# Swapped key order in half of the head pairs: six turnings for eight, a mixing without the empty quarter, and an embedding sum behind a copy

## The chip, the cores and the metric

One core of one Trainium2 chip runs the whole program in one launch. The metric is the device time in microseconds (us), the median of several executions. TensorE (PE in the rows; PEld is its weight load), VectorE (DVE), ScalarE (ACT) and GpSimd (POOL) each run their own list of instructions in order and meet at semaphores. TensorE writes to PSUM, of which the kernel uses eight banks of 128 partitions x 512 float32.

## The reference

```python
# x: 128 sequences of 128 token codes
h = embed(x)                                       # position + nesting + segment, then a matrix W
h = h + attention(layernorm(h))                    # 8 heads of 64, causal within the 128 tokens
h = h + moe(layernorm(h))                          # 8 experts, the best 2 of each token
...
q, k, v = einsum(h, wq) + bq, einsum(h, wk) + bk, einsum(h, wv) + bv
logits  = einsum('bqhd,bkhd->bhqk', q / 8, k);  logits = where(k <= q, logits, -1e10)
out     = einsum('bhqk,bkhd->bqhd', softmax(logits), v);  out = einsum(out, wo) + bo
```

## The kernel before

**Stages.** The attention runs over 16 octets of 8 sequences; a loop holds octets 2 to 14, octets 0, 1 and 15 are written out. Behind it comes the experts' stage (from about 932 us on), which the diff leaves as it is. `octet_steps` writes one list of steps, and each engine goes through the same list and issues its own part of each step. So the order within an engine is the order of this list.

**A step.** Step k of an octet (k = 0 to 7, n = k mod 4) holds, for TensorE in this order: the scores of sequence k; one third of the projections of a later group of four sequences (`query`, `value`, `key`, in three float32r products each: high x high, high x low, low x high); one small extra by n (embedding, router's embedding, `normT`, ranks); the turning of the softmax of sequence k-1 (`probsT`); the output projection of sequence k-2 (`project`); and the mixing of sequence k-1 with its values (`mix`). ScalarE takes the results of `query`, `value` and `key` out of PSUM (`qT`, `v`, `kT`), at n = 2 rounds the turned input (`xT_hi`), takes out one half of the turned softmax (`probsT`), does the first half of the exponentials, takes out the mixing (`mixedT`), and does the second half. VectorE masks the scores, scales one half of the softmax of k-1, takes the maxima, does at n = 0 the embedding sum, takes out the other half of the turned softmax, adds the projection to the residual, and then does the rest of its extras (n = 0: the statistics of the norm; n = 1: the norm and the router's top; n = 2: `xT_lo`, the router's choice and statistics; n = 3: the next one-hot table and the router's norm). GpSimd scales the other half of the softmax, adds the residual, and sends rows away.

**Half of the causal square.** The 128 queries of a sequence stand in two halves of 64. High queries see 128 keys, low ones 64. For a half e (even or odd head of a pair) the scores of four pairs are packed into 384 columns: `slots` 0 and 1 are 128 keys of the high queries, slots 2 and 3 are 64 keys of the low ones; the partitions hold two pairs. Turning takes one product per slot, so four per half and eight per sequence, into a bank of 512 columns whose upper right quarter is zeroed once (`s_psz`). The mixing is then one product per head, 128 keys x 64 values with 128 query columns, in which the low queries multiply the zeros of that quarter:

```python
for pair in range(PAIRS):
    for e in range(2):
        head = 2 * pair + e
        T.matmul(ps[e * HD:(e + 1) * HD, MIX, pair * S:(pair + 1) * S], v[gp][:, j, head * HD:(head + 1) * HD],
                 probsT[:, e * PAIRS + pair], start=True, stop=True)
```

In the trace one such float32 product stands as two MATMUL rows, so a mixing has 16.

**Waits that matter here.** The mixing waits for both copies of the turned softmax (`pTa_ready` of ScalarE, `pTb_ready` of VectorE). `mixedT` waits for `mix_full`. The small extra on TensorE writes into the bank of `value` and waits until ScalarE has taken `v` out (`v_ready`). VectorE's embedding sum (line 862) waits for `embed_full` and for GpSimd's residual sum of an earlier group (`residual_ready`, line 575).

## Time and profile before

| | |
|---|---|
| median of 3 runs | 1366.65 us (1365.79 to 1367.94) |
| the profiled execution: time, span | 1370.74 us, 1368.9 us |
| busy over the span: PE, PEld, DVE, ACT, POOL | 1223.6, 1064.3, 1119.8, 985.9, 870.4 us |
| one octet of the loop in the middle of the run | 53.79 us |
| mean granted TensorE clock | 0.974 |

Busy time is the time in which an engine had an instruction running. Products on TensorE overlap one another, so its pace is read from the starts of its rows, not from their durations. Line numbers are those of the kernel before.

### The profile page before, as it was taken

What the parts mean: (1) busy time and instruction counts of PE and PEld (TensorE: products, weight loads), DVE (VectorE), ACT (ScalarE), POOL (GpSimd) and SP (SyncE); (2) the same over time, 40 slices, a digit from 0 to 9 for tenths busy, and PEclk for the clock granted to TensorE, in tenths of its full rate; (3) what the DMA queues carried; (4) which work ended last, traced back from release to release, by engine and by line L of the source; (5) the groups of instructions that cost most, each with busy time, mean ns of one, the idle gap of its engine ahead of it and who ended that gap; (6) DMA issues with size and microseconds to landing.
All of it is one profiled execution on the core that took longest, in us unless ns stands there. A gap on an engine that the chain in (4) does not pass through costs nothing.

```text
span 1368.9 us, 45769 instructions
## 1 busy us (share of the span) xinstructions
PE 1223.6 (89%) x12992; PEld 1064.3 (78%) x12993; DVE 1119.8 (82%) x4107; ACT 985.9 (72%) x3346; POOL 870.4 (64%) x1171
## 2 busy tenths in 40 slices
PE   5899999999999999999999999753999997999996
PEld 4777777777777777777777778643999997998995
DVE  6678888888888888888888888766888885887885
ACT  2888888898898888888888889642455554455553
POOL 5235766666676566666666766645667665676775
PEclk9999999999999999999999999976999999999998
DMA  5240111110111011111110110116899997999994
GB/s 178 95 167 30 44 45 33 49 51 33 37 51 45 33 41 47 45 33 49 44 40 33 52 47 31 56 55 218 291 337 333 335 331 270 304 334 331 338 342 167
DMA packets 95041, 184.62 MB, mean 135 GB/s; under 512 B 18236, under 2 KB 42500, under 8 KB 94852
## 3 DMA queue, kind: packets, MB, share of 16 engines
q1 hardware_dynamic: 54404, 63.45, 15.5%
q10 hardware_dynamic: 20736, 75.80, 14.8%
q0 software_dynamic: 19840, 44.62, 9.2%
q8 instruction: 30, 0.49, 0.2%
q14 instruction: 31, 0.25, 0.1%
HBM read 46.45 MB, written 53.18 MB: 73 GB/s over the span
## 4 chain that ended last, share of the span: by engine, by line
PE 30%; issue 20%; ACT 13%; DVE 13%; DMA 10%; POOL 10%; SPq 2%; POOLq 1%; DVEq 0%; ACTq 0%
ACT probs L721 8%; PE ps L1293 6%; PE ps L1306 5%; DMA v<-xs 3%; PE ps L1181 3%; POOL residual L575 3%; ACT v L713 3%; PE ps L1281 3%; PE ps L1276 3%; PE ps L1183 2%; PE ps L1182 2%; PE ps L1346 2%; DMA kT<-xs 2%; ACT qT L704 2%; DVE probsT L908 1%
## 5 line engine op out<-in xcount | busy, mean ns | idle before, releaser
L721 ACT ACTIVATE probs<-masked,neg_max 128x128 f32<-128x128 f32 (+1 forms) x1024 | 371.1, 367 | 5.4 <-DVE neg_max L903 5.3
L600 POOL DMA_INDIRECT xs<-normed,row x256 | 256.7, 1003 | 79.6 <-issue 72.1
L559 POOL TENSOR_TENSOR probs<-probs,inv_sums 128x384 f32<-128x384 f32 x120 | 99.9, 832 | 162.6 <-DVE inv_sums L850 161.8
L1181 PE MATMUL ps<-xT_hi,w_now 128*128 128x256 f32 x576 | 179.2, 311 | 19.6 <-issue 10.1
L721 ACT ACTIVATION_READ_ACCUMULATOR probs<-masked,neg_max 128x1 f32 x1024 | 194.8, 190 | 0.0
L680 ACT ACTIVATE masked<-ps,w_now 128x256 f32<-128x256 f32 x288 | 121.0, 471 | 72.9 <-PE ps L1183 66.7
L1293 PE MATMUL ps<-probsT,v 128*64 128x128 f32 x2048 | 143.1, 282 | 27.2 <-DVE probsT L908 25.7
L1100 DVE SCALAR_TENSOR_TENSOR probsT<-ps,w_now,masked 128x256 f32<-128x256 f32 x288 | 126.0, 479 | 46.5 <-PE ps L1183 33.0
L1182 PE MATMUL ps<-xT_lo,w_now 128*128 128x256 f32 x576 | 163.2, 283 | 0.0
L1183 PE MATMUL ps<-xT_hi,w_now 128*128 128x256 f32 x576 | 163.1, 283 | 0.0
L1346 PE MATMUL ps<-w,probsT 128*128 x1152 | 153.0, 276 | 3.5 <-DVE probsT L1100 3.1
L1293 PEld LDWEIGHTS ps<-probsT,v 128*64 128x64 f32 x2048 | 114.5, 139 | 46.7 <-issue 37.4
L1346 PEld LDWEIGHTS ps<-w,probsT 128*128 128x128 f32 x1152 | 141.8, 193 | 4.2 <-issue 4.2
L1306 PE MATMUL ps<-w_o,mixedT 128*128 128x136 f32 x1024 | 143.3, 284 | 0.8 <-ACT mixedT L741 0.8
L636 POOL DMA_INDIRECT xs<-probs,v x108 | 104.2, 965 | 54.6 <-issue 28.2
L636 POOL DMA_INDIRECT out_h<-probs,v x108 | 104.1, 964 | 53.7 <-issue 29.7
L898 DVE TENSOR_TENSOR masked<-ps,causal 128x768 f32<-128x768 f32 x128 | 121.3, 948 | 13.4 <-PE ps L1264 8.2
L1306 PEld LDWEIGHTS ps<-w_o,mixedT 128*128 128x128 f32 x1024 | 130.8, 194 | 1.1 <-issue 1.0
L741 ACT COPY mixedT<-ps 128x512 f32<-128x512 f32 x128 | 75.0, 586 | 78.6 <-PE ps L1293 76.8
L1181 PEld LDWEIGHTS ps<-xT_hi,w_now 128*128 128x128 f32 x576 | 110.2, 191 | 26.7 <-issue 17.0
L664 ACT CAST xT_hi<-ps 128x256 fp32r<-128x256 f32 x144 | 53.7, 373 | 99.3 <-PE ps L1326 92.1
L1264 PE MATMUL ps<-kT,qT 64*64 64x128 f32 (+1 forms) x4096 | 115.5, 250 | 0.9 <-ACT kT L707 0.9
(214 smaller groups left out, 3204.6 us busy)
## 6 DMA issues: line engine op xcount, KB each, us to landing
w_now<-w_parts ACTq DMA_DIRECT2D x144, 514.0 KB
v<-xs SPq DMA_DIRECT2D x102, 260.0 KB
kT<-xs SPq DMA_DIRECT2D x34, 260.0 KB
xs<-pad_rows SPq DMA_DIRECT2D x16, 520.0 KB, 2.9
normed<-h SPq DMA_DIRECT2D x32, 256.0 KB, 2.7
xs<-normed,row POOLq DMA_INDIRECT x256, 2.3
w_parts<-in_w SPq DMA_DIRECT2D x1, 2048.0 KB, 9.4
xs<-probs,v POOLq DMA_INDIRECT x108
```

The source lines that it names most:

```text
L600: pool.indirect_dma_start((xs[0], xs_parts)[k], bass.IndirectOffsetOnAxis(ap=row[par][:, k, j:j + 1].bitcast(U32), axis=0), normed2[par][: ...
L636: pool.indirect_dma_start((xs_parts, out)[k], bass.IndirectOffsetOnAxis(ap=xt[j][:, r, GOES_TO[k]:GOES_TO[k] + 1].bitcast(U32), axis=0), y ...
L680: nc.scalar.activation(gate[z][:, f], ps[:, H1[z], f * BLK:(f + 1) * BLK], ACT.Silu, bias=b1_now[j % WBUFS][:, f:f + 1]).then_inc(gate_rea ...
L721: ins = nc.scalar.activation(probs_p[par][:, half, slots[n]], masked_p[par][:, half, slots[n]], ACT.Exp, bias=neg_max[par][:, half, n:n + ...
L898: V.tensor_tensor(masked_p[par], ps[:, SCORES:SCORES + 2, 0:PACK], causal[:].unsqueeze(1).broadcast_to([S, 2, PACK]), ALU.min).then_inc(ma ...
L1100: V.scalar_tensor_tensor(actT[z][:, f], ps[:, H2[z], f * BLK:(f + 1) * BLK], b1_now[j % WBUFS][:, 2 + f:3 + f], gate[z][:, f], ALU.add, AL ...
L1181: T.matmul(dst, w_hi_, x_hi_, start=True, stop=False)
L1182: T.matmul(dst, w_hi_, x_lo_, start=False, stop=False)
L1183: return T.matmul(dst, w_lo_, x_hi_, start=False, stop=True)
L1293: ins = T.matmul(ps[e * HD:(e + 1) * HD, MIX, pair * S:(pair + 1) * S], v[gp][:, j, head * HD:(head + 1) * HD], probsT[:, e * PAIRS + pair ...
L1306: ins = T.matmul(ps[:, QUERY, 0:D2], mixedT[:, n], w_o[:, n], start=(n == 0), stop=(n == PAIRS - 1))
L1346: ins = T.matmul(ps[:, YB[z], r * D:(r + 1) * D], actT[z][:, half, r * S:(r + 1) * S], w2[:, bass.ds(e * 2 * D + half * D, D)], start=(hal ...
```

## The change

1. **Key order.** The turned and rounded input `xT_hi`, `xT_lo` gets 64 further columns per sequence, a second copy of its first 64 tokens, so that tokens 64 to 127, 0 to 63 can be read as one piece (`LHL` = 192 columns). Odd pairs take their keys and their values in this order. ScalarE and VectorE write the further columns with one more instruction each, twice per octet. `value` becomes two sets of three products with 256 columns instead of one set with 512.
2. **Turning.** Slots 2 and 3 now lie in different partitions after turning, so that both turn in one product: three products per half.
3. **Mixing.** The high queries take eight products of 128 keys x 64 values with 64 columns, the low ones eight of 64 keys x 64 values with 64 columns. The quarter of zeros and its clearing are gone. The results lie partly in the last 128 columns of the second turning bank, so the turning of the second half also waits for `mixT_ready`.
4. **Copies.** Both copies of the turned softmax take 384 columns instead of 512. `mixedT` stays at 512 columns.
5. **Embedding sum.** VectorE's step `embed` becomes `embed_add`, which stands behind the residual addition, ahead of `stats`. TensorE's step `embed` stays where it was.

```diff
@@ octet_steps
         late("mix", k - 1)
         if n == 0:
+            steps.append(("embed_add", half + 2))
             steps.append(("stats", half + 2))
@@ scalar: normT, probsT, mix
-                    nc.scalar.copy(xT_hi[par][:], ps[:, bank_of("normT", G, opening)]).then_inc(xhi_ready, 1)
+                    nc.scalar.copy(xT_hi[par][:, :, 0:S], turned_x)
+                    nc.scalar.copy(xT_hi[par][:, :, S:LHL], turned_x[:, :, 0:HQ]).then_inc(xhi_ready, 1)
-                    nc.scalar.copy(probsT[:, 0:4], ps[:, PROBST]).then_inc(pTa_ready, 1)
+                    nc.scalar.copy(probsT_p[:, 0], ps[:, PROBST, 0:PACK]).then_inc(pTa_ready, 1)
-                    nc.scalar.copy(mixedT[:], ps[:, MIX]).then_inc(mixT_ready, 1)
+                    nc.scalar.copy(mixedT[:].rearrange("p n (h q) -> p h n q", h=2), mixed).then_inc(mixT_ready, 1)
@@ vector: embed, xlo, probsT, opening
-                elif kind == "embed":
+                elif kind == "embed_add":
                     dve.wait_ge(embed_full, LEAD + G + 1)
                     dve.wait_ge(residual_ready, LEAD + G - 1)
-                    V.tensor_tensor(xT_lo[par][:], ps[:, bank_of("normT", G, opening)], xT_hi[par][:].bitcast(F32), ALU.subtract).then_inc(xlo_ready, 1)
+                    V.tensor_tensor(xT_lo[par][:, :, 0:S], turned_x, xT_hi[par][:, :, 0:S].bitcast(F32), ALU.subtract)
+                    V.tensor_tensor(xT_lo[par][:, :, S:LHL], turned_x[:, :, 0:HQ], xT_hi[par][:, :, S:LHL].bitcast(F32), ALU.subtract).then_inc(xlo_ready, 1)
-                    V.tensor_copy(probsT[:, 4:8], ps[:, PROBST + 1].rearrange("p (n k) -> p n k", n=4)).then_inc(pTb_ready, 1)
+                    V.tensor_copy(probsT_p[:, 1], ps[:, PROBST + 1, 0:PACK]).then_inc(pTb_ready, 1)
-            V.memset(ps[HQ:S, PROBST:PROBST + 2], 0.0).then_inc(s_psz, 1)
@@ tensor: turning
+            def turn_packed(par, e):
+                for n in range(3):
+                    ins = T.transpose(ps[:, PROBST + e, n * S:(n + 1) * S], probs_p[par][:, e, (2 - n) * S:(3 - n) * S], ident[:])
+                return ins
-                    for n in range(4):
-                        ins = T.transpose(turned(0, n), probs_p[par][:, 0, slots[n]], ident[:])
-                    ins.then_inc(pTa_full, 1)
+                    turn_packed(par, 0).then_inc(pTa_full, 1)
                     pe.wait_ge(scaled1, LEAD + b + 1)
                     pe.wait_ge(pTb_ready, LEAD + b)
-                    for n in range(4):
-                        ins = T.transpose(turned(1, n), probs_p[par][:, 1, slots[n]], ident[:])
-                    ins.then_inc(pTb_full, 1)
+                    pe.wait_ge(mixT_ready, LEAD + b)
+                    turn_packed(par, 1).then_inc(pTb_full, 1)
@@ tensor: value, mix
-                    three(ps[:, VALUE], xT_hi[par][:, cols], xT_lo[par][:, cols], w_hi[:, 2], w_lo[:, 2]).then_inc(v_full, 1)
+                    for n in range(2):
+                        order = slice(n * HQ, n * HQ + S)
+                        ins = three(dst[:, n], xT_hi[par][:, j, order], xT_lo[par][:, j, order], wide_hi[:, n], wide_lo[:, n])
+                    ins.then_inc(v_full, 1)
-                    for pair in range(PAIRS):
+                    for at, pair in enumerate(pair_at):
                         for e in range(2):
-                            head = 2 * pair + e
-                            ins = T.matmul(ps[e * HD:(e + 1) * HD, MIX, pair * S:(pair + 1) * S], v[gp][:, j, head * HD:(head + 1) * HD],
-                                           probsT[:, e * PAIRS + pair], start=True, stop=True)
+                            head, cols = 2 * pair + e, (2 - pair % 2) * S + pair // 2 * HQ
+                            T.matmul(mixed[e * HD:(e + 1) * HD, 1, at], v[gp][:, j, head * HD:(head + 1) * HD],
+                                           probsT_p[:, e, cols:cols + HQ], start=True, stop=True)
+                    for c in range(2):
+                        for n in range(2):
+                            rows = slice(n * HQ, (n + 1) * HQ)
+                            for e in range(2):
+                                head = 2 * (2 * c + n) + e
+                                ins = T.matmul(mixed[e * HD:(e + 1) * HD, 0, pair_at.index(2 * c + n)], v[gp][rows, j, head * HD:(head + 1) * HD],
+                                         probsT_p[rows, e, c * HQ:(c + 1) * HQ], start=True, stop=True)
```

What this does to the lists of the engines is seen at three places of the loop. On VectorE, at step 4 (n = 0), before; `h<-ps,pos_emb` is the embedding sum, `h_0<-ps,residual` the residual addition, `stats` begins the norm:

```order
L902 TENSOR_REDUCE neg_max<-masked 128x2x2 [waits masked_ready]
L903 TENSOR_REDUCE neg_max<-masked 128x2x2
L860 REGISTER_ALU
L862 TENSOR_TENSOR h<-ps,pos_emb 128x4x128 [waits residual_ready,embed_full]
L908 COPY probsT<-ps 128x512 [waits mix_full,pTb_full]
L934 TENSOR_TENSOR h_0<-ps,residual 128x136 [waits project_full]
L872 BN_STATS stats<-h 128x6 [waits normed_ready,embedded]
```

The same place of VectorE's list now:

```order
L911 TENSOR_REDUCE neg_max<-masked 128x2x2 [waits masked_ready]
L912 TENSOR_REDUCE neg_max<-masked 128x2x2
L917 COPY probsT<-ps 128x384 [waits mix_full,pTb_full]
L943 TENSOR_TENSOR h_0<-ps,residual 128x136 [waits project_full]
L867 REGISTER_ALU
L869 TENSOR_TENSOR h<-ps,pos_emb 128x4x128 [waits residual_ready,embed_full]
L879 BN_STATS stats<-h 128x6 [waits normed_ready,embedded]
```

The embedding sum, with its wait for GpSimd, has moved past the copy `probsT` and the residual addition, and now stands between them and the statistics; the copy is narrower.

On TensorE, from the small extra of step 6 (`normT`, line 1220) to the scores of step 7, before; `ident` marks the turnings, `mixedT` the output projection, `probsT,v` the mixing, `kT,qT` the scores:

```order
L1220 MATMUL ps<-ident,normed 128x128 x3
L1276 MATMUL ps<-ident,probs 128x2x64 [waits pTa_ready,scaled0]
L1276 MATMUL ps<-ident,probs 128x2x64
L1276 MATMUL ps<-ident,probs 64x2x64 x2
L1281 MATMUL ps<-ident,probs 128x2x64 [waits pTb_ready,scaled1]
L1281 MATMUL ps<-ident,probs 128x2x64
L1281 MATMUL ps<-ident,probs 64x2x64 x2
L1301 ISA
L1306 MATMUL ps<-w_o,mixedT 128x136 [waits mixT_ready,qk_ready]
L1306 MATMUL ps<-w_o,mixedT 128x136 x3
L1293 MATMUL ps<-probsT,v 64x128 [waits pTb_ready,pTa_ready,mixT_ready]
L1293 MATMUL ps<-probsT,v 64x128 x7
```

The same place of TensorE's list now:

```order
L1229 MATMUL ps<-ident,normed 128x128 x3
L1196 MATMUL ps<-ident,probs 128x128 [waits pTa_ready,scaled0]
L1196 MATMUL ps<-ident,probs 128x128 x2
L1196 MATMUL ps<-ident,probs 128x128 [waits mixT_ready,pTb_ready,scaled1]
L1196 MATMUL ps<-ident,probs 128x128 x2
L1316 ISA
L1321 MATMUL ps<-w_o,mixedT 128x136 [waits mixT_ready,qk_ready]
L1321 MATMUL ps<-w_o,mixedT 128x136 x3
L1301 MATMUL ps<-probsT,v 64x64 [waits pTb_ready,pTa_ready,mixT_ready]
L1301 MATMUL ps<-probsT,v 64x64 x7
L1308 MATMUL ps<-probsT,v 64x64 x8
```

Two turnings are gone, eight mixing products have become sixteen narrower ones, and the second three turnings wait for one semaphore more.

On ScalarE, at step 6 (n = 2), from `kT` to the first exponential, before:

```order
L707 ACTIVATE kT<-ps,bias_qk 128x512 [waits qk_full]
L691 REGISTER_ALU
L693 REGISTER_ALU [waits normT_full]
L694 REGISTER_ALU [waits v_full]
L695 CAST xT_hi<-ps 128x512 [waits qk_full]
L728 COPY probsT<-ps 128x512 [waits mix_full,pTa_full]
```

The same place of ScalarE's list now:

```order
L714 ACTIVATE kT<-ps,bias_qk 128x512 [waits qk_full]
L696 REGISTER_ALU
L698 REGISTER_ALU [waits normT_full]
L699 REGISTER_ALU [waits v_full]
L701 CAST xT_hi<-ps 128x4x128 [waits qk_full]
L702 CAST xT_hi<-ps 128x4x64
L735 COPY probsT<-ps 128x384 [waits mix_full,pTa_full]
```

A second, half as wide rounding stands ahead of the copy, and the copy takes three quarters of the columns. GpSimd's list has the same instructions in the same order as before.

## Rows read from the trace of the kernel before

**Rows 1.** One octet, by windows: busy PE, PEld, DVE, ACT, POOL (instructions), PEclk, DMA.
```profile
634.74:688.53 53.79, 51.01 (x613) 42.09 (x612) 46.88 (x188) 47.41 (x173) 35.69 (x51) 1.00 0.13 42
```

**Rows 2.** Chain that ended last: the piece at which it enters an octet (start, duration).
```profile
634.74 1.78 issue
688.53 1.78 issue
```

**Rows 3.** Waits of that octet: us in total, times, longest.
```profile
PE ps L1293 <- DVE probsT L908: 1.8, 2, 1.2
```

**Rows 4.** Timeline, mixing of step 1 to behind that of step 2: start, duration.
```profile
645.69 1.09 PE L1293 MATMUL ps<-probsT,v 128*64 128x128 f32 x16
...
646.82 0.59 ACT L741 COPY mixedT<-ps 128x512 f32<-128x512 f32 x1 [0.38 <-issue]
...
649.32 0.57 ACT L713 COPY v<-ps 128x512 f32<-128x512 f32 x1
...
649.94 0.42 PEld L1220 LDWEIGHTS ps<-ident,normed 128*128 128x128 f32 x4 [0.48 <-ACT v L713]
...
650.44 0.60 PE L1276 MATMUL ps<-ident,probs 128*128 128x128 f32 x4
...
650.78 0.59 ACT L695 CAST xT_hi<-ps 128x512 fp32r<-128x512 f32 x1 [0.16 <-PE ps L1220]
...
651.27 0.59 ACT L728 COPY probsT<-ps 128x512 f32<-128x512 f32 x1
651.31 1.09 PE L1306 MATMUL ps<-w_o,mixedT 128*128 128x136 f32 x8
...
652.35 1.09 PE L1293 MATMUL ps<-probsT,v 128*64 128x128 f32 x16
...
653.48 0.59 ACT L741 COPY mixedT<-ps 128x512 f32<-128x512 f32 x1 [0.19 <-PE ps L1293]
```

**Rows 5.** Timeline, step 0 and the turning of step 1.
```profile
636.99 0.41 DVE L903 TENSOR_REDUCE neg_max<-masked 128x4 f32<-128x256 f32 x1
...
637.13 1.09 PE L1306 MATMUL ps<-w_o,mixedT 128*128 128x136 f32 x8
...
637.93 0.69 DVE L862 TENSOR_TENSOR h<-ps,pos_emb 128x512 f32<-128x512 f32 x1 [0.54 <-POOL residual L575]
...
638.54 0.68 DVE L908 COPY probsT<-ps 128x512 f32<-128x512 f32 x1
...
639.35 0.86 DVE L872 BATCH_NORM_STATS2 stats<-h 128x6 f32<-128x128 f32 x4
639.37 1.09 PE L1293 MATMUL ps<-probsT,v 128*64 128x128 f32 x16 [1.15 <-DVE probsT L908]
...
641.71 0.83 POOL L559 TENSOR_TENSOR probs<-probs,inv_sums 128x384 f32<-128x384 f32 x1 [3.81 <-DVE inv_sums L850]
...
643.74 0.63 PE L1276 MATMUL ps<-ident,probs 128*128 128x128 f32 x4
...
644.27 0.17 DVE L866 TENSOR_TENSOR h<-ps,pos_emb 128x32 f32<-128x32 f32 x1
```

**Rows 6.** Timeline, VectorE from step 2's residual addition to step 3's; step 3's mixing.
```profile
652.63 0.30 DVE L934 TENSOR_TENSOR h<-ps,residual 128x136 f32<-128x136 f32 x1 [0.43 <-PE ps L1306]
...
658.10 0.68 DVE L908 COPY probsT<-ps 128x512 f32<-128x512 f32 x1
...
658.92 1.09 PE L1293 MATMUL ps<-probsT,v 128*64 128x128 f32 x16
```

**Rows 7.** Groups by line and shape over the whole run: busy us, mean ns of one.
```profile
L1071 DVE TENSOR_TENSOR xT_lo<-ps,xT_hi 128x256 fp32r<-128x256 f32 x144 | 60.8, 422 | 22.3 <-ACT xT_hi L664 21.3
...
L664 ACT CAST xT_hi<-ps 128x256 fp32r<-128x256 f32 x144 | 53.7, 373 | 99.3 <-PE ps L1326 92.1 <-issue 7.2
...
L993 DVE COPY ranks<-ps 128x128 f32<-128x128 f32 x32 | 8.9, 278 | 4.1 <-PE ps L1317 4.1
```

**Rows 8.** Scores (line 1264) alone, narrow half: PE busy (instructions), PEld busy (instructions).
```profile
640.88:641.08 0.20, 0.20 (x24) 0.20 (x16) 1.00 0.00 0
```

More of the change, by code:

```diff
@@ L35 @@
 PACK = 2 * S + 2 * HQ
+LHL = S + HQ
 LISTS = TOPK * EXPERTS
@@ L141, in first_steps @@
 def first_steps():
-    steps = [(w, 0) for w in ("onehot", "split", "embed", "embed_r", "stats", "rstd")] + [("onehot", 1)]
-    steps += [("norm", 0), ("normT", 0), ("embed", 1), ("embed_r", 1), ("xlo", 0), ("bias", 0)]
+    steps = [(w, 0) for w in ("onehot", "split", "embed", "embed_add", "embed_r", "stats", "rstd")] + [("onehot", 1)]
+    steps += [("norm", 0), ("normT", 0), ("embed", 1), ("embed_add", 1), ("embed_r", 1), ("xlo", 0), ("bias", 0)]
     behind = ((("stats", 1), ("rstd", 1)), (("norm", 1), ("normT", 1)), (("xlo", 1),), (("onehot", 2), ("residual", 0)))
@@ L203, in build @@
         normed = sb("normed", [S, GB, D])
-        xT_hi = [sb(f"xT_hi{i}", [D, GB * S], F32R) for i in range(2)]
-        xT_lo = [sb(f"xT_lo{i}", [D, GB * S], F32R) for i in range(2)]
+        xT_hi = [sb(f"xT_hi{i}", [D, GB, LHL], F32R) for i in range(2)]
+        xT_lo = [sb(f"xT_lo{i}", [D, GB, LHL], F32R) for i in range(2)]
         qT = [sb(f"qT{i}", [128, PAIRS, GB * S]) for i in range(2)]
@@ L239, in build @@
         probsT = sb("probsT", [S, HEADS, S])
+        probsT_p = probsT[:].rearrange("p n k -> p (n k)")[:, 0:2 * PACK].rearrange("p (e c) -> p e c", e=2)
         mixedT = sb("mixedT", [128, PAIRS, S])
+        pair_at = (1, 3, 0, 2)
         h2 = [sb(f"h2_{i}", [S, GB, D2]) for i in range(2)]
@@ L283, in build @@
              for t in (*probs, masked[0]) for m in range(HEADS * S // ROW)][0:XBUFS]
-        x3_hi = [xT_hi[0][:, 0:BLK], xT_hi[1][:, 0:BLK]]; x3_lo = [xT_lo[0][:, 0:BLK], xT_lo[1][:, 0:BLK]]
+        x3_hi, x3_lo = [[t[:].rearrange("p j c -> p (j c)")[:, 0:BLK] for t in x] for x in (xT_hi, xT_lo)]
         gate = [masked[1][:, 4 * i:4 * i + 4].rearrange("p (a b) s -> p a (b s)", a=2) for i in range(2)]
@@ L494, in _ @@
             link(pool.memset(causal[:], HUGE))
-            for n in (1, 3, 4, 5):
+            for n in (1, 2, 4, 5):
                 link(pool.tensor_copy(causal[:, n * HQ:(n + 1) * HQ], triangle[:]))
@@ L694, in step @@
                     act.wait_ge(qk_full, LEAD + 2 * PAIRS * (G - 1))
-                    nc.scalar.copy(xT_hi[par][:], ps[:, bank_of("normT", G, opening)]).then_inc(xhi_ready, 1)
+                    turned_x = ps[:, bank_of("normT", G, opening)].rearrange("p (j s) -> p j s", j=GB)
+                    nc.scalar.copy(xT_hi[par][:, :, 0:S], turned_x)
+                    nc.scalar.copy(xT_hi[par][:, :, S:LHL], turned_x[:, :, 0:HQ]).then_inc(xhi_ready, 1)
                 elif kind in ("query", "key"):
@@ L893, in step @@
                     dve.wait_ge(xhi_ready, LEAD + G + 1)
[L894 removed]
+                    turned_x = ps[:, bank_of("normT", G, opening)].rearrange("p (j s) -> p j s", j=GB)
+                    V.tensor_tensor(xT_lo[par][:, :, 0:S], turned_x, xT_hi[par][:, :, 0:S].bitcast(F32), ALU.subtract)
+                    V.tensor_tensor(xT_lo[par][:, :, S:LHL], turned_x[:, :, 0:HQ], xT_hi[par][:, :, S:LHL].bitcast(F32), ALU.subtract).then_inc(xlo_ready, 1)
                 elif kind == "scores":
@@ L1229, in step @@
                     cols = slice(pair * 128, (pair + 1) * 128)
-                    three(ps[:, QUERY], w_hi[:, 0, cols], w_lo[:, 0, cols], xT_hi[par][:], xT_lo[par][:]).then_inc(qk_full, 1)
+                    three(ps[:, QUERY], w_hi[:, 0, cols], w_lo[:, 0, cols], xT_hi[par][:, :, 0:S], xT_lo[par][:, :, 0:S]).then_inc(qk_full, 1)
                 elif kind == "key":
@@ L1234, in step @@
                     cols = slice(pair * 128, (pair + 1) * 128)
-                    three(ps[:, KEY], w_hi[:, 1, cols], w_lo[:, 1, cols], xT_hi[par][:], xT_lo[par][:]).then_inc(qk_full, 1)
+                    order = slice(HQ, LHL) if pair % 2 else slice(0, S)
+                    three(ps[:, KEY], w_hi[:, 1, cols], w_lo[:, 1, cols], xT_hi[par][:, :, order], xT_lo[par][:, :, order]).then_inc(qk_full, 1)
                 elif kind == "value":
@@ L1264, in step @@
                                 ins = T.matmul(ps[c * HQ:(c + 1) * HQ, SCORES + e, slots[n]], qT[gp][rows, pair, at + high * HQ:at + high * HQ + HQ],
-                                               kT[gp][rows, pair, at:at + (S if high else HQ)], start=True, stop=True)
+                                               kT[gp][rows, pair, at + (n == 3) * HQ:at + (S if n != 2 else HQ)], start=True, stop=True)
                     ins.then_inc(scores_full, 1)
                 elif kind == "probsT":
-                    if type(o) is int and b == 0:
-                        pe.wait_ge(s_psz, 1)
                     if final and i >= 0:
@@ L1305, in step @@
                     for n in range(PAIRS):
-                        ins = T.matmul(ps[:, QUERY, 0:D2], mixedT[:, n], w_o[:, n], start=(n == 0), stop=(n == PAIRS - 1))
+                        ins = T.matmul(ps[:, QUERY, 0:D2], mixedT[:, n], w_o[:, pair_at[n]], start=(n == 0), stop=(n == PAIRS - 1))
                     ins.then_inc(project_full, 1)
```

10 lines of the change are left out of this document (4 added, 6 removed).

## The prediction

> **What bounds the kernel now.** I read the windows first, then the chain, the waits, and the timeline of one octet. The loop is the place: an octet lasts 53.79 us in the windows, and the chain enters one octet and the next that far apart [rows 1, 2]. In it TensorE has work for 51.0, ScalarE for 47.4, VectorE for 46.9 and GpSimd for 35.7 us. A reader should see that nothing has much room: with TensorE made much faster, ScalarE and VectorE would still need about 48 us with their own small gaps.
>
> TensorE's busy time says little of what sets the pace. The timeline shows a ring through two engines [rows 4]. Mixing begins at 645.69, ScalarE starts `mixedT` at 646.82 when its last product is out, does half of the exponentials, `qT` and `v` (ends at 649.89), and only then may TensorE start `normT` (its load waited 0.48 us for `v`). Turnings (650.44 to 651.31), projection (to 652.35) and the next mixing follow. Ring: 6.66 us from mixing to mixing. What TensorE does meanwhile (scores, projections) isn't on this ring, since it ends in that wait.
>
> At step 0 the ring is broken by VectorE [rows 5]. Its maxima end at 637.40, but the embedding sum waits 0.54 us for GpSimd's residual, so the copy `probsT` starts at 638.54 and ends at 639.22. The projection's eight products started at 637.13, and 1.04 later (as at step 2, 651.31 to 652.35) the mixing could have begun, at 638.17; it begins at 639.37. Such waits cost 1.8 us in the octet, at its two steps with n = 0 [rows 3].
>
> At step 3 VectorE itself sets the pace [rows 6]: from the residual addition at 652.63 it works without a wait for others to the end of its copy (658.78), and the mixing follows 0.14 later. I use 0.15 for that step from copy to mixing, as 639.22 to 639.37.
>
> **Prices.** Eight turnings take 0.87 us [rows 4], 0.11 each, so two fewer give 0.22, on the ring. The copy on VectorE falls from 0.68 at 512 columns towards 0.28 at 128 [rows 5, 7]: 0.55 at 384, a gain of 0.13. On ScalarE 0.59 at 512 and 0.37 at 256 [rows 4, 7] make 0.48, a gain of 0.11. The further column set costs ScalarE 0.37 and VectorE 0.42 [rows 7], twice an octet; successive instructions overlap by about 0.08 to 0.1 (`xT_hi` ends at 651.37, the copy starts at 651.27), so 0.27 and 0.34 are added.
>
> The mixing is the unknown. Today its 16 instructions run for 1.09 us [rows 4]: eight pairs in the two column halves at the 0.11 of a turning (128 columns too) make 0.88, and 0.21 is its beginning and the way out of the last one. A change of the products' shape costs something as well: from the projection's start to the mixing's is 1.04 for eight products, 0.9 by the same 0.11, so 0.14. The narrow scores ran 16 products and 16 loads within 0.20 us, four in about 0.05 to 0.06 [rows 8]. If narrow mixing keeps that pace, the first half takes 8 pairs x 0.06 = 0.48, the second 4 fours x 0.06 = 0.24; with 0.14 for the change of shape that now lies between them, and 0.21, it is 1.07. The other bound is that pairs over all 128 rows stay at 0.11: 0.88 in place of 0.48, so 1.47. Below, without any cost of the change, it is 0.93. I take 1.07, as the scores are the nearest rows: nothing is won on the ring, and `mixedT` starts about as late after the mixing as now (1.13). TensorE's later work starts a little sooner, which only gives it a longer wait for `v`. The same wait covers `value`'s six products of 256 columns for three of 512, up to some 0.2 us of it.
>
> The Trainium skill weighs against this half. Its page "TensorE: Matmul & The Clock Gate" (section LDWEIGHTS) gives a load its columns over 1.2 in ns, so 53 ns at 64 columns, and its Part 3 lets loads overlap running products only in other row groups. By it 16 loads in one row group would take 0.85 us (an estimate), the upper bound above. Rows 8 speak against it: 16 loads of 64 columns, in two row groups, in 0.20 us.
>
> The new wait for `mixT_ready` ahead of the second turnings costs nothing: that copy ends at 647.41 and the turnings begin at 650.44; the projection behind waited for it already. `mixedT` keeps 512 elements. The clearing of PSUM ran once. GpSimd gets nothing new.
>
> **Step by step**, each counted twice per octet.
> - Steps 0 and 4: the waits of 1.8 go (both together), and 0.22 of turning at each: -2.24. The embedding sum no longer waits: GpSimd's residual lets it go at 637.93 today, before the projection is out.
> - Steps 1 and 5: VectorE now carries the embedding sum behind the residual addition, which starts with the mixing. So 0.1 to that start, 0.21 for it, 0.61 for the sum: the statistics begin 0.92 after the mixing began. From there to the end of L866 it is 5.09 today (639.35 to 644.44), less about 0.2 that it waits or overlaps: 4.85. Copy 0.55, 0.15 to the mixing: 6.47, against 6.32 today (639.37 to 645.69). VectorE replaces the ring as the pace here: +0.15 each, +0.3.
> - Steps 2 and 6: the ring alone would give -0.22. ScalarE, from `mixedT` to `mixedT`, takes 6.66 with 0.16 and 0.19 of waiting, so 6.31 of its own; +0.27 - 0.11 makes 6.47: -0.19 each, -0.4.
> - Steps 3 and 7: VectorE is already the pace, +0.34 - 0.13: +0.2 each, +0.4.
>
> Sum: -1.9 us an octet. For 13 octets of the loop that is -25. Octets 0 and 1 have the same steps: -4. The last octet has no embedding; turnings and copies lie in its chain, about -0.25 for each of eight sequences: -2. The opening gets the further columns in its chain: +0.7 (0.27 + 0.34, partly twice). Together -30 us. Against the profiled execution (1370.74 with its span of 1368.9 and 1.8 around) that is 1340.5; the median of the runs is 4.1 lower, so **1336 us**.
>
> **Rivals.**
> - *More is won* (0.18). If VectorE and ScalarE catch up in slack I counted twice, and the mixing runs in 0.93, each step gains 0.22 + 0.14 beside the 1.8: -4.7 an octet, some -70 us, about 1296. For it: none of the two is busy for more than 47.4 us. Against: per step they are full, as at step 3.
> - *VectorE's delay reaches GpSimd* (0.12). The reciprocals of the first half now come after the embedding sum, so GpSimd's scaling at 641.71 to 642.54 moves back by about 0.9 against TensorE, whose turning starts at 643.74: 1.2 of room shrinks to 0.2 or 0.3. If that scaling is late by 0.5, it costs 1.0 an octet: about 1350.
> - *Loads pace the first half of the mixing* (0.13). Then it runs for 1.47, the ring gains 0.22 and loses 0.4: +0.2 at all eight steps against the 1.8, so about -0.3 an octet: 1361. For it: today's pairs at 0.11 could as well be paced by their two loads; against it: rows 8. The Trainium skill's rule above is this rival.
> - *Slower* (0.08): both halves of the mixing stay at one product per 0.055 us as now, so 32 take 1.76 + 0.14 + 0.21 against 1.09. That is +1.0 on the ring, less 0.22, at each step: 8 x 0.8 - 1.8 = +4.6 an octet, about 1435. It decides from about 0.45 us more per mixing on.
> - *Nothing comes of it* (0.06): another wait takes the place of the 1.8, say masking for exponentials, and the rest evens out: 1366.
> - My forecast holds 0.43.
>
> A measurement of this kernel tells about 0.2 per cent, 2.7 us, from no change. Faster: forecast, the first two rivals and most of the third, 0.85. Same: 0.07. Slower: 0.08. The range takes in GpSimd's delay and the slow first half (1361), and about half of the way to 1296: 1302 to 1362.
>
> **What the next profile would show.** Right: at steps 0 and 4 no wait of the mixing for VectorE's copy of more than 0.2; six turnings in 0.66; a mixing that runs for about 1.07, with `mixedT` 1.1 behind its start; at steps 1 and 3 the mixing released by VectorE's copy with hardly any wait in VectorE; an octet of 51.9. Wrong: a mixing of 1.3 us or more, turnings that wait for GpSimd's scaling at steps 1 and 5, or an octet at 50 or less, with VectorE and ScalarE fuller than I count them.

## The result, and the profile after

The changed kernel takes 1464.5 us (median of 10 runs, 1454.9 to 1469.2) against 1369.0 for the kernel before beside it (10 runs, 1365.8 to 1373.7): 1.069 times as long, 95% interval 1.066 to 1.072. The forecast was 1336. The profiled execution has a span of 1460.2 us, 91 more than before.

Windows of the changed kernel, in the columns of [rows 1]; from one mixing of step 1 to that of the next octet, twice, then five us behind a pause.
```profile
653.87:716.00 62.13, 51.81 (x748) 42.83 (x749) 45.85 (x191) 47.19 (x175) 36.29 (x51) 0.95 0.12 39
779.04:832.69 53.65, 50.09 (x749) 41.38 (x749) 47.33 (x191) 47.56 (x175) 35.90 (x51) 1.00 0.14 44
...
700.30:705.30 5.00, 3.32 (x36) 2.67 (x37) 1.31 (x4) 0.00 (x0) 0.00 (x0) 0.50 0.01 3
```
Most octets of the loop last 61 to 64 us; one of those that end with a jump lasts 53.65, almost the 53.79 of [rows 1]. So two questions: what are the 8 to 10 us, and why does even the undisturbed octet gain nothing?

Timeline of TensorE across the loop's turn (start, duration, wait in brackets); products of scores are L1277, of mixing L1301 and L1308, where [rows 8] had L1264 and [rows 4] L1293.
```profile
694.06 0.69 PE L1301 MATMUL ps<-probsT,v 128*64 128x64 f32 x16 [0.20 <-DVE probsT L917]
694.67 0.46 PE L1308 MATMUL ps<-probsT,v 64*64 64x64 f32 x16
700.29 1.13 PE L1277 MATMUL ps<-kT,qT 64*64 64x128 f32 x16 [5.16 <-issue]
703.11 0.70 PE L1277 MATMUL ps<-kT,qT 64*64 64x64 f32 x16 [1.68 <-issue]
703.74 0.79 PE L1189 MATMUL ps<-xT_hi,w_hi 128*128 128x512 f32 x1
```
The mixing of the last step is out, the scores of the next octet stand first in the loop's body, and between them TensorE stands for 5.16 us, then again for 1.68, with no semaphore that it waits for ("issue"). Behind it the granted clock is 0.50, the lower level (1.2 GHz), for five us: the first wide product takes 0.59 us to its successor against 0.34 in an undisturbed step. The chain that ended last goes through the same gap, and the waits show how often it comes and who waits behind it.

Chain of the changed kernel, the piece at that place.
```profile
695.13 5.16 issue
```
Waits of the whole run: us in total, times, longest. Eleven of the loop's twelve turns have it, in two pieces.
```profile
DVE masked L907 <- PE ps L1277: 83.6, 16, 8.0
PEld ps L1277 <- issue: 78.0, 26, 5.4
...
PE ps L1277 <- issue: 72.4, 23, 5.3
```
DMA queues, the kernel before: packets, MB, share of 16 engines.
```profile
q8 instruction: 30, 0.49, 0.2%
```
The same row of the changed kernel.
```profile
q8 instruction: 133, 2.18, 0.7%
```
This queue brings instructions, 16 kB a packet (2.18 MB / 133). The trace before has no such packet between 203 and 848 us; the trace after has two at the start of a pause and one at its end (695.7, 696.0 and 700.7 us here) and six more in the rest of the octet. In the octet behind the one turn without a pause it has none at all (816 to 873 us): there the whole body was at hand.

### The profile page after: what moved, and what is told of

It reads as the page before. It is cut to its first block, busy times and chain, and to the rows that moved or that the text cites. A ratio compares the mean times of both kernels' runs of the same rounds, so it can differ in the third digit from the quotient of the medians.

```text
span 1460.2 us, 50184 instructions
## 1 busy us (share of the span) xinstructions
PE 1230.3 (84%) x15168; PEld 1075.3 (74%) x15169; DVE 1107.6 (76%) x4138; ACT 980.7 (67%) x3378; POOL 876.7 (60%) x1171
## 3 DMA queue, kind: packets, MB, share of 16 engines
q8 instruction: 133, 2.18, 0.7%
## 4 chain that ended last, share of the span: by engine, by line
PE 27%; issue 25%; DVE 19%; POOL 12%; DMA 9%; ACT 5%; SPq 1%; POOLq 1%; DVEq 1%; ACTq 0%
POOL xs L605 7%; PE ps L1321 5%; PE ps L1189 4%; PE ps L1196 4%; DMA v<-xs 3%; PE ps L1190 3%; PE ps L1191 3%; ACT probs L728 3%; PE ps L1361 2%; DVE masked L907 2%; PE ps L1301 2%; POOL probs L564 2%; DVE stats L879 2%; DVE stats L948 2%; DMA xs<-probs,v 2%
## 5 line engine op out<-in xcount | busy, mean ns | idle before, releaser
L605 POOL DMA_INDIRECT xs<-normed,row x256 | 255.3, 997 | 79.4 <-issue 72.6
L564 POOL TENSOR_TENSOR probs<-probs,inv_sums 128x384 f32<-128x384 f32 x120 | 99.6, 830 | 172.3 <-DVE inv_sums L857 171.6
L907 DVE TENSOR_TENSOR masked<-ps,causal 128x768 f32<-128x768 f32 x128 | 121.0, 945 | 87.5 <-PE ps L1277 83.6
L1277 PE MATMUL ps<-kT,qT 64*64 64x128 f32 (+1 forms) x4096 | 122.4, 258 | 73.5 <-issue 72.4
L1277 PEld LDWEIGHTS ps<-kT,qT 64*64 64x64 f32 x4096 | 107.5, 142 | 78.5 <-issue 78.0
L1196 PE MATMUL ps<-ident,probs 128*128 128x128 f32 x768 | 122.9, 288 | 36.6 <-POOL probs L564 16.6
L711 ACT ACTIVATE qT<-ps,bias_q 128x512 f32<-128x512 f32 x128 | 86.3, 674 | 93.2 <-PE ps L1191 93.1
L1196 PEld LDWEIGHTS ps<-ident,probs 128*128 128x128 f32 x768 | 83.5, 143 | 58.1 <-POOL probs L564 25.1
```

The source lines that it names most:

```text
L564: pool.tensor_tensor(part, part, inv_sums[par][:, 0].unsqueeze(2).broadcast_to([S, 6, HQ]), ALU.mult).then_inc(scaled0, 1)
L605: pool.indirect_dma_start((xs[0], xs_parts)[k], bass.IndirectOffsetOnAxis(ap=row[par][:, k, j:j + 1].bitcast(U32), axis=0), normed2[par][: ...
L907: V.tensor_tensor(masked_p[par], ps[:, SCORES:SCORES + 2, 0:PACK], causal[:].unsqueeze(1).broadcast_to([S, 2, PACK]), ALU.min).then_inc(ma ...
L1196: ins = T.transpose(ps[:, PROBST + e, n * S:(n + 1) * S], probs_p[par][:, e, (2 - n) * S:(3 - n) * S], ident[:])
L1277: ins = T.matmul(ps[c * HQ:(c + 1) * HQ, SCORES + e, slots[n]], qT[gp][rows, pair, at + high * HQ:at + high * HQ + HQ], kT[gp][rows, pair, ...
```

## The experiments

Where periods are named, "step 2" is the time from the mixing of step 1 to that of step 2, as in the prediction. They are read from the starts of the mixing in the timeline; here side by side, each kernel in one octet of the middle of the loop without a jump's pause, from one mixing of step 1 to the next (us):
```
step                                     0     1     2     3     4     5     6     7    octet
before [rows 1, 4]                      7.62  6.32  6.66  6.57  7.23  6.32  6.66  6.41  53.79
predicted                               6.50  6.47  6.47  6.77  6.11  6.47  6.47  6.61  51.9
before, written out (e2)                7.54  6.32  6.66  6.58  7.04  6.32  6.66  6.38  53.50
changed, its undisturbed octet          6.63  6.57  7.11  6.99  6.33  6.39  7.12  6.52  53.65
changed, written out (e1)               6.19  6.56  7.04  6.99  6.18  6.24  7.05  6.59  52.84
before, embedding sum moved (e3)        6.50  6.69  7.12  6.57  6.49  6.36  7.19  6.41  53.33
changed, out, sum back (e8)             7.12  6.09  6.44  6.85  6.94  6.09  6.51  6.58  52.63
changed, out, writes 3+5 (e7)           6.19  6.56  6.45  6.92  6.19  6.24  6.45  6.93  51.92
before, out, sum moved, 3+5 (e10)       6.43  6.68  6.68  6.69  6.41  6.36  6.66  6.73  52.64
changed, out, sum back, 3+5 (e11)       7.14  6.09  6.45  6.81  6.95  6.09  6.52  6.69  52.74
e7, columns copied by GpSimd (e9)       6.19  6.57  6.43  6.94  6.50  6.24  6.43  6.97  52.27
e9, writes 3+3+2 (e12)                 10.28  6.73  6.43  6.45  8.75  6.17  6.43  6.26  57.51
```

**TensorE's loop written out, in both kernels (e1, e2).**
```
-            with pe.Fori(2, octets - 1) as o:
+            for o in range(2, octets - 1):
                 for st in octet_steps(2):
                     step(o, st)
```


> The changed kernel, with TensorE's loop over octets 2 to 14 written out as 13 copies, so that TensorE never jumps back; all other engines keep their loops, and no product, wait or order changes. Theory (TensorE stops at each jump back because its loop body has become too long to stay loaded, and is fetched again by the instruction queue): the 5 us pause with nothing waited for and the low clock behind it go, each octet takes 53.6 us as the one undisturbed octet of the changed kernel does against 62.5, so about 1462 - 12 x 8.8 = 1356 us, 1345 to 1368. Rival one (the pause is a wait for data at the octet's first scores, of the moved embedding sum or of the scaling on GpSimd): unchanged, 1455 to 1470. Rival two (instructions that are fetched for the first time cost as much as fetched again): 1455 to 1480 with pauses spread over the octet.

> The control: the kernel before, with TensorE's loop written out in the same way. Theory (the body before stayed loaded, so a turn of its loop cost little): within 0.6% of the kernel before, 1359 to 1368 us, a few tenths of a us less for each turn. Rival (writing out by itself brings a large gain, whatever the body's length): below 1345. Rival two (each first fetch costs): above 1400.

Measured: the changed kernel at 1358.2 us, 0.9941 of before (0.9895 to 0.9987); the kernel before at 1366.0, 0.9982 (0.9958 to 1.0006). The same products in the same order, without the jump back, are 106 us faster in the one and about the same in the other. Between the two written-out kernels, so without any pause, the whole change is worth 8 us, and their intervals overlap. The pauses are gone:

Waits of e1, all of this line with "issue" (once, at an early place).
```profile
PEld ps L1277 <- issue: 1.3, 1, 1.3
```
DMA queue of e1.
```profile
q8 instruction: 107, 1.75, 0.5%
```
DMA queue of e2.
```profile
q8 instruction: 90, 1.47, 0.4%
```
Twelve copies more of the body brought the kernel before 90 - 30 = 60 packets: 5.0 a copy, 82 kB. For the changed kernel the packets to take off are those of a loop without fetches, 33 in e6 below, and one more since e6's body is about one packet shorter: 107 - 34 = 73, 6.1 a copy, 100 kB (an estimate). The products and loads of an octet, 1497 for 1225 in the windows, give the same. The texts of e5 and e6 reckon with 105 kB, from 107 - 30, which also counts the longer octets outside the loop. In its loop the changed kernel fetched 133 - 34 = 99 packets, nine for each of its 11 pauses: more than the body holds. That it also fetches what lies behind the jump and is not used would explain this; no run shows what the packets hold.

**A body twice as long, in the kernel before (e5).**
```
-            with pe.Fori(2, octets - 1) as o:
-                for st in octet_steps(2):
-                    step(o, st)
+            with pe.Fori(1, octets // 2 - 1) as t:
+                for half in range(2):
+                    for st in octet_steps(2):
+                        step(2 * t + half, st)
+            for st in octet_steps(2):
+                step(octets - 2, st)
```


> The kernel before, with TensorE's loop making two octets a turn (six turns for octets 2 to 13, octet 14 written out behind): the same instructions in the same order, only the body between two jumps is twice as long. Written out, one octet of the kernel before took 60/12 = 5 fetches of 16 KB more, so this body is about 164 KB (an estimate) against 82, and the changed kernel's 105. Theory (a long body is fetched again at each jump, with a pause of about 7 to 9 us in all each time): five or six pauses at the jumps, 1366 + 6 x 8 = 1400 to 1420 us. Rival (the pause belongs to the swapped keys or the extra products, not to the body's length): 1360 to 1370, no pause.

Measured: 1400.2 us, 1.0224 of before (1.0180 to 1.0267), as the theory said. Nothing of the change is in this kernel, and it pauses at all five of its jumps back.

Timeline of e5 at its first jump.
```profile
253.64 1.09 PE L1293 MATMUL ps<-probsT,v 128*64 128x128 f32 x16
257.98 0.89 PE L1264 MATMUL ps<-kT,qT 64*64 64x128 f32 x30 [3.24 <-issue]
260.83 0.37 PE L1264 MATMUL ps<-kT,qT 64*64 64x64 f32 x2 [1.96 <-issue]
```
Windows of e5: the octet with this jump, and the one behind it.
```profile
213.76:274.12 60.36, 53.66 (x614) 44.02 (x613) 46.92 (x188) 47.72 (x174) 35.68 (x50) 0.94 0.12 40
274.12:327.94 53.82, 51.20 (x613) 42.13 (x613) 47.21 (x188) 47.47 (x174) 36.60 (x51) 1.00 0.13 44
```
So the length of the body between two jumps makes the pause, not the swapped keys.

**A shorter body, in the changed kernel (e6).** In the loop this kernel leaves out the products of the low queries, the second half of each mixing.
```
-                    for c in range(2):
+                    for c in range(2 if type(o) is int else 0):
                         for n in range(2):
                             rows = slice(n * HQ, (n + 1) * HQ)
```


> The changed kernel with its loop, without the second 16 products of each mixing (the narrow, lower half) in octets 2 to 14; that half of the mixed values is stale there. Per octet 8 x 16 products and 8 x 16 loads fewer, so the body falls from 105 KB to about 89 (an estimate: 256 of some 1600 instructions of 64 to 66 bytes, as 105 KB over 1605 makes them). Theory: fewer pauses or none, and the octet shorter by up to 8 x 0.28 us of products where the ring sets the pace: 1335 to 1360 us without pauses, up to 1410 with a pause on every second turn. Rival (the pause has nothing to do with the body's length): a pause at every turn as in the changed kernel, 1440 or more.

Measured: 1354.0 us, 0.9896 (0.9861 to 0.9930), with the loop, and no pause at any turn.

DMA queue of e6.
```profile
q8 instruction: 33, 0.54, 0.2%
```
Windows of e6: one octet.
```profile
628.99:681.32 52.33, 48.20 (x620) 39.19 (x621) 45.75 (x191) 47.42 (x175) 36.25 (x51) 1.00 0.13 43
```
It lasts 0.5 us less than e1's: that is what the narrow products, 8 x 0.28 us of TensorE, cost there. By its 1241 products and loads the body has about 83 kB (82 x 1241 / 1225, an estimate). So a body of 83 kB turned without a pause every time, one of 100 kB paused at 11 turns of 12.

**The parts apart (e3, e4, e8).** The edit of e3, and undone in e4 and e8 (e8 with the loop written out as well):
```
+            steps.append(("embed_add", half + 2))
             steps.append(("stats", half + 2))
...
-                elif kind == "embed":
+                elif kind == "embed_add":
```


> The kernel before with one part of the change alone: VectorE's embedding sum stands one step later, behind the copy of the turned weights. TensorE's instructions are the same in number. Theory: no pause at the loop's turn; steps 0 and 4 of an octet gain at most the 0.66 us by which they stood above the other steps, twice an octet, so 1350 to 1367 us. Rival (the moved sum, and what waits behind it, makes the pause): 1440 to 1480.

> The changed kernel with VectorE's embedding sum put back to where it stood before: the swapped keys, six turnings and 16 narrower products of mixing alone. Theory: the pause stays at each turn of the loop, as TensorE's body is as long, 1455 to 1485 us. Rival (the moved sum makes the pause): 1340 to 1367.

> The changed kernel with TensorE's loop written out and VectorE's embedding sum where it was before: the swapped keys, six turnings and new mixing alone, without the pauses. Theory (parts add up: the sum's move alone gained 0.46 us an octet, all together 0.95, so the rest gains about 0.5): octet of 53.1 to 53.3 us, 1358 to 1365. Rival (the parts hinder each other: the rest alone is worth as much as all together or more): octet of 52.9 or less, 1357 or less.

Measured: e3 1360.8 us, 0.9941 (0.9916 to 0.9966), with 30 packets and no pause. e4 1409.3, 1.0321 (1.0248 to 1.0394): outside the ranges of theory and rival. The pause stays without the moved sum, but only 6 of 12 turns have it, mostly every other one, although TensorE's instructions are those of the changed kernel. e8 1355.6, 0.9886 (0.9844 to 0.9928): the rival was right. Swapped keys, turnings and mixing alone give an octet of 52.63 us, better than e1 with the sum moved as well (52.84). So the two parts hinder each other: the moved sum wins 0.93 and 0.76 at steps 0 and 4 (e8 to e1), and loses 0.60 and 0.54 at steps 2 and 6, 0.47 and 0.15 at 1 and 5, 0.14 at step 3.

**Whose queue holds steps 2 and 6 (e7, e10, e11).** The timeline of e1, from the mixing of step 0 (L1301): GpSimd's scaling of step 1 (L564), its scatter writes (L605), its scaling of step 2, VectorE's reciprocal for it (L857, the first of the two), the turnings (L1196).
```profile
311.81 0.69 PE L1301 MATMUL ps<-probsT,v 128*64 128x64 f32 x16
...
315.31 0.83 POOL L564 TENSOR_TENSOR probs<-probs,inv_sums 128x384 f32<-128x384 f32 x1 [3.88 <-DVE inv_sums L857]
...
319.24 0.99 POOL L605 DMA_INDIRECT xs<-normed,row  x1 [0.30 <-issue]
...
320.54 0.96 POOL L605 DMA_INDIRECT xs<-normed,row  x1 [0.30 <-issue]
320.74 0.13 DVE L857 RECIPROCAL inv_sums<-sums 128x2 f32<-128x2 f32 x1
...
321.81 0.96 POOL L605 DMA_INDIRECT xs<-normed,row  x1 [0.30 <-issue]
322.80 0.83 POOL L564 TENSOR_TENSOR probs<-probs,inv_sums 128x384 f32<-128x384 f32 x1
...
323.69 0.87 PE L1196 MATMUL ps<-ident,probs 128*128 128x128 f32 x6 [0.39 <-POOL probs L564]
```
The reciprocals for step 2 were ready at 320.87, the scaling began at 322.80, behind the fourth write. The writes in turn stand behind the scaling of step 1, which waits for VectorE's reciprocals of that step; with the embedding sum moved ahead of these it begins 3.50 us behind the mixing of step 0, where [rows 5] have 2.34 (641.71, 639.37). The edit of e7, e10 (kernel before, with e2's and e3's edits) and e11 (e8):
```
-            late("scatter", half - 3, 0, GB)
+            late("scatter", half - 3, 0, 3)
         elif n == 1:
-            late("scatter", half - 3, GB, TOPK * GB)
+            late("scatter", half - 3, 3, TOPK * GB)
```


> The changed kernel with TensorE's loop written out, and GpSimd's eight scatter writes of a group split three and five instead of four and four over two steps, so that the scaling of steps 1 and 5 stands behind three. In the written-out kernel these steps take 7.05 us against 6.66 before, and the six turnings wait 0.39 and 0.40 us for that scaling, which starts 0.02 us behind the fourth write though its sums were ready 1.9 us earlier. Theory (GpSimd's queue, pushed back by the moved embedding sum, holds the turnings): steps 1 to 2 and 5 to 6 at 6.65 to 6.75, the octet at 52.1 to 52.3, so about 1358 - 13 x 0.7 = 1349 us, 1345 to 1353. Rival (ScalarE with its further column set paces these steps anyway): 7.0 stays or the wait moves to ScalarE, 1355 to 1360.

> The kernel before with TensorE's loop written out, VectorE's embedding sum moved, and the scatter writes three and five: no swapped keys, eight turnings, the old mixing. With the sum's move alone steps 1 to 2 and 5 to 6 took 7.12 and 7.19 us. Theory (the same queue on GpSimd held the turnings there): they fall to about 6.5, the octet from 53.33 to 52.0 to 52.4, 1361 - 13 x 1.1 = 1347 us; then the swapped keys are worth only about 0.3 us an octet beside it. Rival (here the ring of 6.66 with eight turnings stays the pace): 6.7 at these steps, octet 52.6 or more, 1352 or more.

> The changed kernel written out, with the embedding sum back in its old place and the scatter writes three and five. Its steps 1 to 2 and 5 to 6 already took 6.45 and 6.51 us with four and four. Theory (without the moved sum GpSimd is in time, so the split has nothing to win): octet 52.5 to 52.7, 1353 to 1358 us. Rival (fewer writes ahead of the scaling help everywhere): octet below 52.3, 1350 or less.

Measured: e7 1347.9 us, 0.9834 (0.9795 to 0.9872); e10 1350.5, 0.9878 (0.9845 to 0.9912); e11 1352.9, 0.9891 (0.9866 to 0.9916). The writes were it: in e7 steps 2 and 6 fall from 7.04 to 6.45, further than the theory's 6.65 to 6.75, and one write less before the scaling is worth 0.9 us an octet. In e11, where the sum is not moved, the split wins nothing (52.74 against 52.63). In e10 steps 2 and 6 fall to 6.67, which is the ring of [rows 4] again, as its rival said for these steps; its octet of 52.64 missed the theory's 52.0 to 52.4. Against e7 the swapped keys are then worth 0.7 us an octet; of whole times the two intervals overlap.

Windows of e7, one octet.
```profile
310.23:362.15 51.92, 48.89 (x749) 40.99 (x749) 46.80 (x191) 46.49 (x175) 36.88 (x51) 1.00 0.14 46
```

**What paces step 3 (e9, e12).** The edit of e9 (on e7):
```
-                    nc.scalar.copy(xT_hi[par][:, :, S:LHL], turned_x[:, :, 0:HQ]).then_inc(xhi_ready, 1)
-                    V.tensor_tensor(xT_lo[par][:, :, S:LHL], turned_x[:, :, 0:HQ], xT_hi[par][:, :, S:LHL].bitcast(F32), ALU.subtract).then_inc(xlo_ready, 1)
+                    pool.tensor_copy(xT_hi[par][:, :, S:LHL], xT_hi[par][:, :, 0:HQ])
+                    pool.tensor_copy(xT_lo[par][:, :, S:LHL], xT_lo[par][:, :, 0:HQ]).then_inc(wide_ready, 1)
```


> The written-out kernel with scatter writes three and five, and the second column set of the turned inputs (xT_hi and xT_lo, columns 128 to 191) copied by GpSimd from columns 0 to 63, in place of ScalarE's and VectorE's further instructions; the first query of a group waits for these copies too. Theory (VectorE paces steps 2 to 3 and 6 to 7, at 6.92, by work without a gap, of which the further xT_lo takes 0.33): these steps fall to 6.55 to 6.65, the octet from 51.93 to 51.2 to 51.5, about 1348 - 13 x 0.6 = 1340 us. Rival (GpSimd, with two copies more, is late with its next work or slows VectorE): 1346 to 1356.

Measured: 1342.6 us, 0.9837 (0.9796 to 0.9879), as e7 by the ratio; steps 3 and 7 stay at 6.94 and 6.97. The theory's 6.55 to 6.65 was missed, and its octet too: 52.27, as step 4 takes 6.50 where e7 has 6.19. The rival had the way right (GpSimd slows VectorE), but not its 1346 to 1356 us. The time of the instruction that VectorE no longer has came back in another:

Timeline of e9, the two scalings between the mixings of steps 2 and 3 (GpSimd's half, then VectorE's).
```profile
322.74 0.84 POOL L565 TENSOR_TENSOR probs<-probs,inv_sums 128x384 f32<-128x384 f32 x1
322.97 1.03 DVE L938 TENSOR_TENSOR probs<-probs,inv_sums 128x384 f32<-128x384 f32 x1
```
The same in e7, and once more there between the mixings of steps 6 and 7.
```profile
320.60 0.84 POOL L564 TENSOR_TENSOR probs<-probs,inv_sums 128x384 f32<-128x384 f32 x1
321.16 0.70 DVE L932 TENSOR_TENSOR probs<-probs,inv_sums 128x384 f32<-128x384 f32 x1
...
346.40 0.85 POOL L564 TENSOR_TENSOR probs<-probs,inv_sums 128x384 f32<-128x384 f32 x1
346.76 0.91 DVE L932 TENSOR_TENSOR probs<-probs,inv_sums 128x384 f32<-128x384 f32 x1
```
And in the kernel before, between the mixings of steps 1 and 2.
```profile
648.98 0.84 POOL L559 TENSOR_TENSOR probs<-probs,inv_sums 128x384 f32<-128x384 f32 x1
649.36 0.89 DVE L923 TENSOR_TENSOR probs<-probs,inv_sums 128x384 f32<-128x384 f32 x1
```
VectorE's ends 0.42 or 0.43 us behind the end of GpSimd's each time, however late behind its start it began: it does not get on while the other runs. Where VectorE's begins first, as in e9 between the mixings of steps 3 and 4, it takes 0.56 and GpSimd's 1.19 in place of 0.84.
```profile
329.20 0.56 DVE L938 TENSOR_TENSOR probs<-probs,inv_sums 128x384 f32<-128x384 f32 x1
329.26 1.19 POOL L565 TENSOR_TENSOR probs<-probs,inv_sums 128x384 f32<-128x384 f32 x1
```
The last run takes the hold at step 3 away, by getting GpSimd's scaling out sooner (on e9; the third part stands behind `route_rstd` of step 2):
```
+            late("scatter", half - 3, 0, 3)
...
+            late("scatter", half - 3, 3, 6)
...
+            late("scatter", half - 3, 6, TOPK * GB)
```


> The last kernel (TensorE written out, second columns copied by GpSimd) with the scatter writes of a group in three, three and two over steps 0, 1 and 2, where they were three and five. In the last kernel step 2 to 3 stayed at 6.94: VectorE's scaling of the second half took 1.03 us instead of 0.56, since it ended 0.43 behind the end of GpSimd's scaling of the first half, which stood behind the fifth write and started 0.84 us after its sums were ready. Theory (VectorE's scaling doesn't get on while GpSimd's runs; with GpSimd in time, the 0.33 saved by the copies comes out): VectorE's scaling back to 0.56 to 0.70 at steps 2 and 6, these steps at 6.45 to 6.65, the octet at 51.2 to 51.7, 1328 to 1340 us. Rival (the two later writes push GpSimd's ranks or hold VectorE's normalising, which waits for the writes of the group before): octet 52.0 or more, 1341 to 1360.

Timeline of e12, the same two.
```profile
287.73 0.82 POOL L566 TENSOR_TENSOR probs<-probs,inv_sums 128x384 f32<-128x384 f32 x1 [1.95 <-DVE inv_sums L865]
288.57 0.56 DVE L939 TENSOR_TENSOR probs<-probs,inv_sums 128x384 f32<-128x384 f32 x1
```
Waits of e12, whole run.
```profile
DVE normed L1033 <- DMA xs<-normed,row: 83.6, 27, 3.9
```
Measured: 1411.9 us, 1.0295 (1.0268 to 1.0323), above both ranges. Both ways came true, the rival's at a higher price than it said: the scaling takes 0.56, and step 3 falls to 6.45, step 7 to 6.26; and the two late writes are not landed when VectorE wants to overwrite their rows, 3.1 us at each step 4 and 0 (83.6 / 27). The fastest versions are e7 and e9, at 0.983 to 0.984 of before.

## Why the prediction was wrong, step by step

- **"For 13 octets of the loop that is -25"** is the step that failed. It multiplies one octet's gain and takes the jump between octets for free, as [rows 2] showed it. The sum had durations for every product but no term for the length of TensorE's body, which the change carries from 82 to about 100 kB. Eleven pauses with the low clock behind them: the octets of the loop that end with a jump sum to 739.4 us against 12 x 53.65 = 643.8, so +95.6. That was on neither the forecast's list nor a rival's, and it is all of the loss. Without the pauses e1 gains 12 us (1369.8 to 1358.2) where the sum had 30. Of the 18 that are missing, 13 x 0.97 = 13 are the steps below (52.84 for 51.87); the rest lies outside the loop and is not accounted for here.
- **Steps 0 and 4**, -2.24: held. 6.19 and 6.18 in e1 make -2.48; the wait of [rows 3] is gone.
- **Steps 1 and 5**, +0.3: 6.56 and 6.24 in e1, +0.16 together, where 6.47 was meant for each.
- **Steps 2 and 6**, -0.4: wrong in e1, +0.77. The rival "VectorE's delay reaches GpSimd" came true, one step further on than it said: the reciprocals and with them GpSimd's scaling of step 1 are late by 1.16 (3.50 for 2.34), which step 1's own turnings hardly feel; but the four writes queued behind it push the scaling of step 2, and there the turnings wait 0.39, at step 6 0.40. With one write less ahead e7 has -0.42.
- **Steps 3 and 7**, +0.4: +0.60 in e1, +0.87 in e7. VectorE is the pace, as said, and step 7 of e1 has the +0.2. Missing was that VectorE's instructions take longer beside GpSimd's, so that a shift of GpSimd's queue shows up in VectorE's durations. In e7 it is the scaling: 0.70 and 0.91 for 0.56. In e1 it is a small cast at step 3, 0.36 where the kernel before and e7 have 0.17 and 0.16; it ends with a scatter write (below). That the write holds it is read from these rows, no run tests it.
- **Mixing**, 1.07 between 0.93 and 1.47: `mixedT` starts 1.14 us behind the mixing's start in e1 (318.38 to 319.52, below), where 1.13 was meant; the second half starts 0.61 behind the first, where 0.48 and 0.14 for the change of shape made 0.62, and 0.28 before the scores. The whole runs for 1.07 (318.38 to 319.45), as said; how the 0.61 divides, the rows don't tell. By the rule of the Trainium skill that the prediction weighed (the page "TensorE: Matmul & The Clock Gate", section LDWEIGHTS), 16 loads in the first half would have taken 0.85 (an estimate). The trace has 0.58 for them, so the measurement decides against it, and [rows 8] were the nearer guide.

Timeline of e1, one mixing: weight loads and products of both halves, ScalarE's `mixedT`.
```profile
318.35 0.58 PEld L1301 LDWEIGHTS ps<-probsT,v 128*64 128x64 f32 x16 [0.27 <-issue]
318.38 0.69 PE L1301 MATMUL ps<-probsT,v 128*64 128x64 f32 x16
318.99 0.33 PEld L1308 LDWEIGHTS ps<-probsT,v 64*64 64x64 f32 x16
318.99 0.46 PE L1308 MATMUL ps<-probsT,v 64*64 64x64 f32 x16
...
319.52 0.58 ACT L748 COPY mixedT<-ps 128x512 f32<-128x512 f32 x1 [0.28 <-PE ps L1308]
```
Groups of e1 by line and shape, as in [rows 7]: the two copies, the further columns.
```profile
L917 DVE COPY probsT<-ps 128x384 f32<-128x384 f32 x128 | 70.7, 552 | 44.1 <-PE ps L1196 43.1
L735 ACT COPY probsT<-ps 128x384 f32<-128x384 f32 x128 | 61.3, 479 | 34.6 <-PE ps L1196 31.4
...
L903 DVE TENSOR_TENSOR xT_lo<-ps,xT_hi 128x256 fp32r<-128x256 f32 x32 | 13.3, 415 | 0.0
L702 ACT CAST xT_hi<-ps 128x256 fp32r<-128x256 f32 x32 | 12.1, 378 | 0.0
```
Timeline of e1, behind the mixing of step 2: a scatter write and VectorE's cast.
```profile
326.37 0.95 POOL L605 DMA_INDIRECT xs<-normed,row  x1 [0.30 <-issue]
...
326.94 0.36 DVE L983 CAST top_no<-top_at 128x8 f32<-128x8 uint32 x1
```
- **Copies, turnings, further columns**: 0.55 and 0.48 for the copies (0.55, 0.48), 0.71 for six turnings to the projection (0.66), 0.38 and 0.42 for the further columns (0.37, 0.42). **The wait for `mixT_ready`** and **the six products of `value`** stayed hidden: `normT` still waits 0.22 for `v` behind them in e1.

The octet of e7, 51.92, is the 51.9 of the forecast, but by luck: e7 has two things that the forecast's kernel has not, the split writes and a loop written out (0.3 us an octet in e2, 53.50 for 53.79), and the terms differ, as steps 0, 1, 4 and 5 gave 0.4 more than was said and steps 3 and 7 took it. Over the loop its gain is 13 x 1.9 = 24 us, and 0.0166 of 1371 measured is 23.

What stays open: why at 100 kB eleven turns of twelve pause in one kernel and six in another with the same TensorE instructions (e4), when the body can be at hand as a whole. No run here tells what decides it, and none shifts the body against the borders of the packets.

## What to carry to other kernels

Before you add instructions to a loop, count what its body holds on that engine and look at the instruction queue's row: a kernel whose loop runs without fetches can lose that at once, and no duration in its trace warns of it; writing the loop out on that one engine took it away here. Where work is moved ahead on one in-order engine, follow it through the next engine's queue to what stands behind there, not only to its direct reader. An instruction saved on VectorE counts only when what holds its neighbours, here GpSimd's scaling, is out of the way.
